# Two layers of attention and experts on eight cores: the norms' rows are loaded once and widened on TensorE, the spreading matrix is made on GpSimd, and some transfers and memsets change their place

## The chip, the cores and the metric

The kernel runs on all 8 cores of one Trainium2 chip, each with two of the 16 sequences of 256 tokens and all the weights. The cores don't talk to each other. The metric is the device time of the slowest core, in microseconds, as the median of several executions.

## What is computed

Two layers, each an attention and a mixture of experts on tokens of width 128, kept in f32 accuracy. Cut to what matters here:

```python
xn = layernorm(x)
# layer 0: attention with relative positions (16 heads of 8), and FFN 0
n  = layernorm(xn) * g1 + be1
x1 = xn + n + (n @ mix_w + mix_b)
n2 = layernorm(x1) * g2 + be2
ffn0 = x1 + sum of the best 2 of 8 experts: silu(n2 @ w1 + b1) @ w2 + b2
x  = x + attn0(xn) + ffn0
# layer 1: attention without positions, and a block with its own attention
xn = layernorm(x)
o1 = layernorm(xn + attn(xn)) * ln1_g + ln1_b
acc = sum of the best 2 of 8 experts: gelu(o1 @ We1 + be1) @ We2 + be2
x  = x + attn1(xn) + layernorm(o1 + acc) * ln2_g + ln2_b
```

## The kernel before

A core's data are two batches (the two sequences), each as 2 tiles of 128 tokens. Every engine runs a list of steps written out by hand (ORDER), in that order, and waits with semaphores. So a wait of one step holds up every later step of that engine. Names are "what.number". There are six attentions: 0 and 1 are the first layer's (one per batch), 2 and 4 those of the second layer's block, 3 and 5 the second layer's own, for batch 0, 0, 1, 1.

The loads are issued by two queues. SyncE's (SP) gives out X of batch 0, Wq, mix_w, five rows of biases and gains, far, toep, X of batch 1, router weights and then the experts. ScalarE's gives out eye, Wk, cols (per-partition columns of biases), spread, Wv and const. The five rows (L0_attn_bv, L0_attn_bo, L0_ffn_g1, L0_ffn_be1, L0_ffn_mix_b) are wanted on all 128 partitions, so one DMA reads them 128 times (`partition_broadcast`).

The start, by engine (L is a line of the kernel):

- VectorE (DVE): var_x.0 (L1211 to L1216: statistics, mean and variance, variance plus epsilon), norm_x.0 (L1223), the same for n1, then bias0.0 (adds two of the rows, L1206), take_v.0 (adds the row bv to the values), q_low.0 and k_low.0 (L1265), var_x.1, mask_spread.0 to .3 (L1250), add_mix.0, q_low.1, partial_max.0 (L1276 and L1283) and so on.
- GpSimd (POOL): memsets, root.0 (L715, a power of -0.5), copy_wk.0, root.1, far.0 (waits for far and toep), spread_copy.0, gain_n1.0 (multiplies and adds two rows, L721 and L723), place.0 (L771 and L775: it sets vz, the padded values of the second layer, to 0 with ones in a column), mask.0, mask.1 (L741), half_b1.0, root.2.
- TensorE (PE): fill.10 (ten products whose result isn't used, L945), turn_x.0 (transposes, L840), fill.2, q.0 (L856), v.0 (L848, waits for Wv), k.0, turn_n1.0, k.1, q.1, spread.0 (L872) and so on. A fill keeps TensorE busy.
- ScalarE (ACT): copy_wq.0, take_x.0 (L522), high_q.0 and high_k.0 (L535), and so on.

In the middle, batch 0's second norm is var_x.2 on DVE, root.6 on GpSimd, norm_x.2 on DVE, then turn_x.2 and qk.2 on TensorE. On GpSimd root.6 stands behind shift.13 (L751). On DVE there stand behind norm_x.2: router.1, bias1.2, divide.4, compare.1, low.2, partial_max.28.

In the second layer q and k are kept as a high and a low half of f32. high (ScalarE, L612 or L615) and low (DVE, L1332 or L1336) write them to `halves`; put (SP) sends both at once to DRAM (by_head), 512 KB, when low is done; copies (SP, L485) bring them back in six DMAs in another layout, four of high halves and two of low ones; GpSimd's clear has zeroed the target before. Then TensorE computes most.n (L1017) for the maxima. Ahead of most.16, the first of attention 4, stand fill.4, up.33, turn_values.15, qk.5 and fill.5 (L1102).

At the end, for each batch: var_acc (DVE), a root (GpSimd), norm_acc (DVE: normalise L1223, multiply by ln2_g L1502, add the rest and store to X L1504), then the store. add_o.5 (L1206) adds the last attention's output.

Of the kernel before, what the change touches and what calls it, by code (L numbers as in the profile page):

```python
# [12 lines left out]
B, L, D = 2, 256, 128  # L13
# [70 lines left out]
        put.2 copies.2 put.3 copies.3 maxima.2 maxima.3 put.4 copies.4 put.5 copies.5 maxima.4 maxima.5 store.0 store.1  # L84
    """,
    "tensor": """
        fill.10 turn_x.0 fill.2 q.0 v.0 k.0 turn_n1.0 k.1 q.1 spread.0 spread.1 fill.3 spread.2 fill.1 spread.3 fill.1
# [32 lines left out]
        copy_wq.0 take_x.0 high_q.0 high_k.0 take_n1.0 high_k.1 high_q.1 exp.0 exp.1 take_x.1 take_hid.0 take_values.0  # L120
# [44 lines left out]
        var_acc.2 norm_acc.2 add.24 add.25 add.26 add.27 add_b2.3 add.28 divide.23 add.29 add.30 add.31 var_acc.3  # L165
        add_o.5 norm_acc.3
    """,
    "gpsimd": """
        root.0 copy_wk.0 root.1 far.0 spread_copy.0 gain_n1.0 place.0 mask.0 mask.1 half_b1.0 root.2 mask.2 shift.0
        shift.1 root.3 root.4 mask.3 shift.2 shift.3 gain_n1.1 shift.4 root.5 shift.5 mask.4 shift.6 clear.2 mask.5  # L170
        shift.7 shift.8 mask.6 shift.9 shift.10 mask.7 shift.11 shift.12 shift.13 root.6 clear.3 shift.14 shift.15
# [36 lines left out]
def build(nc, a, out):  # L208
# [4 lines left out]
    with ctx:  # L213
# [6 lines left out]
        def signal(name, per=1):  # L220
# [15 lines left out]
        spread_once = sb("spread_once", [2 * GD, GH * P])  # L236
# [84 lines left out]
        x0_loaded, x1_loaded, eye_loaded, spread_loaded, const_loaded, cols_loaded, wq_loaded, wk_loaded, wv_loaded, wo_loaded = (  # L321
            semaphore(n) for n in ("x0_loaded", "x1_loaded", "eye_loaded", "spread_loaded", "const_loaded", "cols_loaded", "wq_loaded", "wk_loaded",
# [8 lines left out]
        vz_ready, zero_ready, wq_ready, wk_ready = (semaphore(n) for n in ("vz_ready", "zero_ready", "wq_ready", "wk_ready"))  # L331
        by_head = nc.dram_tensor("by_head", (4, P, 2, 2, L), f32).ap()
# [28 lines left out]
        halves_out = signal("halves_out", 16)  # L361
# [1236 lines left out]
```

## Time and profile before

| what | us |
|---|---|
| median of 3 runs | 281.33 |
| lowest, highest | 280.44, 281.67 |
| profiled execution | 282.46 |
| its span on the slowest core (5) | 280.7 |
| spans of the cores | 276.3 to 280.7 |
| busy: PE, DVE, ACT, GpSimd | 257.7, 189.9, 157.8, 62.2 |

The profile is of one execution, and its page is of the slowest core; the trace has all eight. A span goes from the first to the last instruction of a core. "PEclk" or the granted clock is the share of TensorE's full speed, 2.4 GHz, that it was given; the lower of its two levels is 1.2 GHz. In a timeline a row may hold several like instructions (x4), and a product of f32 counts as two. "[1.52 <-DMA ...]" is idle time of the engine ahead of the row, and what ended it.

### The profile page before, as it was taken

The numbers are of one execution on the slowest core, as the hardware profiler recorded it, in microseconds if no ns is written. First come the engines' busy times: TensorE is split into PE (matmuls) and PEld (weight loads), VectorE is DVE, ScalarE is ACT, GpSimd is POOL, SyncE is SP. The second block draws the span as 40 slices with busy tenths as digits, with TensorE's granted clock in tenths as the row PEclk, the third lists the DMA queues.
The fourth block names the chain that finished last, engine by engine and source line by source line (L and its number), as shares of the span: only waits on it lengthen the run. The fifth ranks groups of instructions, "written<-read, shape, count | busy, mean of one in ns | idle before, by whom it ended". The sixth has DMA issues, their size and how long they took to land.

```text
span 280.7 us, 6295 instructions; the slowest of 8 cores (276.3 to 280.7 us)
## 1 busy us (share of the span) xinstructions
PE 257.7 (92%) x2387; PEld 216.9 (77%) x2387; DVE 189.9 (68%) x474; ACT 157.8 (56%) x309; POOL 62.2 (22%) x70
## 2 busy tenths in 40 slices
PE   6478799999999989999999999989999999999991
PEld 4367678898978879868887876777788777989990
DVE  3388998997877668798999963458887114264224
ACT  2140258472742654768427687992335999992530
POOL 6276551341552332051000020400000003000000
PEclk9889799999999999999999999999999999999998
DMA  4889898000000000045100000131300000000000
GB/s 97 251 225 278 150 289 262 2 2 0 1 2 2 0 2 0 2 154 164 60 2 19 2 21 0 77 116 75 112 4 19 21 2 2 2 0 19 4 0 19
DMA packets 13516, 17.27 MB, mean 62 GB/s; under 512 B 2016, under 2 KB 8560, under 8 KB 13488
## 3 DMA queue, kind: packets, MB, share of 16 engines
q1 hardware_dynamic: 12688, 16.50, 20.5%
q10 hardware_dynamic: 800, 0.39, 0.5%
q8 instruction: 19, 0.31, 0.5%
q14 instruction: 9, 0.07, 0.1%
HBM read 14.00 MB, written 2.36 MB: 58 GB/s over the span
## 4 chain that ended last, share of the span: by engine, by line
PE 73%; DVE 10%; DMA 6%; ACT 4%; issue 3%; SPq 1%; POOL 1%; ACTq 1%; DVEq 0%; POOLq 0%
PE up_bank L1065 13%; PE down_bank L1084 10%; PE value_bank L1084 9%; PE score L1065 6%; PE score L916 5%; PE value_bank L983 4%; DMA wv<-in_L_attn_Wv 3%; PE small L848 3%; PE score L1017 3%; PE score L957 3%; PE value_bank L976 3%; PE score L1031 2%; PE score L903 2%; DVE pm L1276 2%; PE small L840 2%
## 5 line engine op out<-in xcount | busy, mean ns | idle before, releaser
L593 ACT ACTIVATE probs<-score 128x1024 f32<-128x1024 f32 x48 | 47.7, 1023 | 17.8 <-PE score L957 13.7
L1065 PE MATMUL up_bank<-hidT,w 128*128 128x256 f32 x176 | 46.9, 389 | 0.8 <-ACT half_up L568 0.4
L1316 DVE TENSOR_REDUCE most<-score 128x4 f32<-128x1024 f32 x32 | 38.1, 1221 | 5.3 <-PE score L1017 3.8
L715 POOL TENSOR_TENSOR rstd<-ve,half 128x2 f32<-128x2 f32 x12 | 8.6, 720 | 148.6 <-DVE ve L1216 148.5
L568 ACT ACTIVATE half_up<-up_bank,half_b 128x256 f32<-128x256 f32 x64 | 26.9, 474 | 24.4 <-PE up_bank L1065 22.1
L1065 PEld LDWEIGHTS up_bank<-hidT,w 128*128 128x128 f32 x176 | 30.2, 190 | 6.3 <-ACT half_up L568 1.8
L1084 PE MATMUL down_bank<-w,hT 128*128 128x128 f32 x256 | 32.9, 277 | 0.0
L1084 PE MATMUL value_bank<-w,hT 128*128 128x128 f32 x256 | 32.8, 277 | 0.0
L1084 PEld LDWEIGHTS down_bank<-w,hT 128*128 128x128 f32 x256 | 31.1, 192 | 1.5 <-issue 0.2
L1084 PEld LDWEIGHTS value_bank<-w,hT 128*128 128x128 f32 x256 | 30.9, 192 | 1.1
L1395 DVE SCALAR_TENSOR_TENSOR hT<-tanh_up,half_up 128x512 f32<-128x512 f32 x32 | 22.4, 705 | 3.7 <-ACT tanh_up L576 2.9
L1276 DVE TRANSPOSE_TENSOR_REDUCE pm<-score 128x16 f32<-128x512 f32 x32 | 22.1, 704 | 3.8 <-PE score L916 1.9
L751 POOL TENSOR_TENSOR shift<-nm,const 16x512 fp32r<-16x512 f32 x16 | 17.2, 1078 | 32.6 <-DVE nm L1289 32.3
L916 PE MATMUL score<-qx,toep 128*128 128x128 f32 x168 | 22.7, 275 | 0.0
L576 ACT ACTIVATE tanh_up<-half_up 128x512 f32<-128x512 f32 x32 | 20.2, 632 | 1.0
L916 PEld LDWEIGHTS score<-qx,toep 128*128 128x128 f32 x168 | 20.8, 191 | 0.0
L570 ACT ACTIVATE hT<-up_bank,b 128x256 f32<-128x256 f32 x24 | 10.0, 470 | 17.1 <-PE up_bank L1065 17.1
L1065 PE MATMUL score<-hidT,w 128*128 128x256 f32 x80 | 19.0, 381 | 0.0
L741 POOL TENSOR_TENSOR qm<-qs,const 128x1024 fp32r<-128x1024 f32 x8 | 16.0, 2003 | 9.6 <-PE score L916 9.2
L570 ACT ACTIVATE hT<-score,b 128x256 f32<-128x256 f32 x40 | 15.9, 485 | 3.9 <-PE score L1065 3.9
L983 PE MATMUL value_bank<-probs,vz 128*32 128x128 f32 x512 | 17.3, 276 | 0.2 <-DVEq L1419 0.2
L1065 PEld LDWEIGHTS score<-hidT,w 128*128 128x128 f32 x80 | 14.5, 191 | 1.8 <-issue 0.2
(174 smaller groups left out, 415.0 us busy)
## 6 DMA issues: line engine op xcount, KB each, us to landing
w<-in_L_ffn_w SPq DMA_DIRECT2D x2, 1024.0 KB, 11.5
w<-in_L_ffn_We SPq DMA_DIRECT2D x2, 1024.0 KB, 12.0
by_head<-halves SPq DMA_DIRECT2D x4, 512.0 KB, 2.9
ks<-by_head SPq DMA_DIRECT2D x12, 128.0 KB, 2.7
qs<-by_head SPq DMA_DIRECT2D x12, 128.0 KB, 2.7
qs<-mostT SPq DMA_DIRECT2D x4, 128.0 KB, 2.6
rows<-in_rows SPq DMA_DIRECT2D x1, 448.0 KB, 6.4
rows<-in_rows SPq DMA_DIRECT2D x1, 320.0 KB, 9.5
```

The source lines that it names most:

```text
L568: last = act.activation(half_up[:, i % 2, ft % 2, :], src, ACT.Identity, scale=0.5, bias=half_b1[:, at])
L570: last = act.activation(hT[:, e % HIDDEN, ft, :], src, ACT.Gelu, bias=b1[:, 1, at])
L576: act.activation(tanh_up[:, i % 2, :, :], half_up[:, i % 2, :, :], ACT.Tanh).then_inc(tanh_done.sem, 1)
L593: act.activation(probs[:, x % KEPT, :], src[:, :], ACT.Exp, scale=SCALE).then_inc(probs_ready.sem, 1)
L751: pool.tensor_tensor(shift[0:16, k % 2, :, :], nm[:, k % 2, :].unsqueeze(1).broadcast_to((16, 16, 32)), const[0:16, EYE16:EYE16 + 16].unsq ...
L916: last = pe.matmul(view[:, :, m * RHO:(m + 1) * RHO], toep[:, at:at + P], qx[:, s // T % 2, :, l0:l0 + RHO], start=False, stop=True, skip_ ...
L983: last = pe.matmul(values_out[GD * n:GD * (n + 1), 0:P], vz[:, att % 2, kb, u, PAIR * (z % G) + e, :], p[:, at:at + P], start=u == kb == 0 ...
L1065: last = pe.matmul(hidden_bank(i)[:, (ft % 2) * L:(ft % 2 + 1) * L], w1[:, layer_of(f), e, ft * P:(ft + 1) * P], hidT[:, f % B, :], start= ...
L1084: last = pe.matmul(down_out[place][:, t * D:(t + 1) * D], hT[:, e % HIDDEN, ft, t * P:(t + 1) * P], w2[:, layer_of(f), e, ft, :], start=ft ...
L1276: last = v.tensor_reduce(pm[:, k % 2, kb * 16:(kb + 1) * 16], score_of(("scores", k))[:, kb * UH * U:(kb + 1) * UH * U].rearrange("p (b c) ...
L1316: v.tensor_reduce(most[:, att % 2, :, PAIR * jp:PAIR * jp + PAIR, g].rearrange("p t e -> p e t"), score_of(("most", m)).rearrange("p (e t ...
L1395: v.scalar_tensor_tensor(hT[:, e % HIDDEN, 2 * pair:2 * pair + 2, :], tanh_up[:, i % 2, :, :], 1.0, half_up[:, i % 2, :, :], ALU.add, ALU. ...
```

## The change

The five rows are loaded once, as 2.5 KB on one partition (rows_once), and two f32 products with a column of ones (widen_rows.0, in the place of fill.2) bring them to all partitions in PSUM; ScalarE copies them to SBUF (take_rows.0). Who waited for the DMA of rows now waits for rows_ready. cols moves from ScalarE's queue to SP's. The spreading matrix is no longer loaded: spread_copy.0 makes it from eye in two copies, and stands right behind copy_wk.0. On GpSimd mask.0 moves ahead of gain_n1.0, and place.0 to behind shift.13. put and copies are split into high and low parts with their own semaphores. norm_acc becomes centre_acc, (acc - mean) * ln2_g, which doesn't need the root, and then times the root plus the rest.

```diff
 "tensor":
-        fill.10 turn_x.0 fill.2 q.0 v.0 k.0 turn_n1.0 k.1 q.1 spread.0 spread.1 fill.3 spread.2 fill.1 spread.3 fill.1
+        fill.9 turn_x.0 widen_rows.0 q.0 v.0 k.0 turn_n1.0 k.1 q.1 spread.0 spread.1 fill.3 spread.2 fill.1 spread.3 fill.1
 "scalar":
-        copy_wq.0 take_x.0 high_q.0 high_k.0 take_n1.0 high_k.1 high_q.1 exp.0 exp.1 take_x.1 take_hid.0 take_values.0
+        copy_wq.0 take_x.0 take_rows.0 high_q.0 high_k.0 take_n1.0 high_k.1 high_q.1 exp.0 exp.1 take_x.1 take_hid.0 take_values.0
 "vector":
-        var_acc.2 norm_acc.2 add.24 add.25 add.26 add.27 add_b2.3 add.28 divide.23 add.29 add.30 add.31 var_acc.3
-        add_o.5 norm_acc.3
+        var_acc.2 centre_acc.2 norm_acc.2 add.24 add.25 add.26 add.27 add_b2.3 add.28 divide.23 add.29 add.30 add.31 var_acc.3
+        centre_acc.3 add_o.5 norm_acc.3
 "gpsimd":
-        root.0 copy_wk.0 root.1 far.0 spread_copy.0 gain_n1.0 place.0 mask.0 mask.1 half_b1.0 root.2 mask.2 shift.0
+        root.0 copy_wk.0 spread_copy.0 root.1 far.0 mask.0 gain_n1.0 mask.1 half_b1.0 root.2 mask.2 shift.0
...
-        shift.7 shift.8 mask.6 shift.9 shift.10 mask.7 shift.11 shift.12 shift.13 root.6 clear.3 shift.14 shift.15
+        shift.7 shift.8 mask.6 shift.9 shift.10 mask.7 shift.11 shift.12 shift.13 place.0 root.6 clear.3 shift.14 shift.15
 loads of SP:
+            load(sp, cols_loaded, cols[:, :], a["cols"])
+            load(sp, rows_loaded, rows_once[:, :], a["rows"][0:FIRST_ROWS].rearrange("(o r) d -> o (r d)", o=1))
             load(sp, mix_loaded, mixw[:, :], a["L0_ffn_mix_w"])
-            load(sp, rows_loaded, rows[:, 0:FIRST_ROWS, :], a["rows"][0:FIRST_ROWS].partition_broadcast(P))
 loads of ScalarE:
-            load(act, cols_loaded, cols[:, :], a["cols"])
-            load(act, spread_loaded, spread_once[:, :], a["spread"])
 sync:
-            def put(att):
-                sp.wait_ge(qk_low.sem, qk_low.at(att - 2, 1))
-                sp.dma_start(by_head[att - 2], halves[:, :, :, :].bitcast(f32)).then_inc(halves_out.sem, 16)
+            def put(att, part, made, out_):
+                sp.wait_ge(made.sem, made.at(att - 2, 1))
+                sp.dma_start(by_head[att - 2, :, :, part, :], halves[:, :, part, :].bitcast(f32)).then_inc(out_.sem, 16)
+            def copies(att, own, out_):
+                if own == 0:
+                    sp.wait_ge(cleared.sem, cleared.at(att - 2, 1))
+                    if att > 2:
+                        sp.wait_ge(copies_landed.sem, copies_landed.at(att - 2, 0))
+                sp.wait_ge(out_.sem, out_.at(att - 2, 16))
                 for parts, which, kinds in ((ks, 1, (0, 0, 1)), (qs, 0, (0, 1, 0))):
                     for r, part in enumerate(kinds):
+                        if part == own:
...
 tensor:
+                elif what == "widen_rows":
+                    pe.wait_ge(rows_loaded, counts[rows_loaded])
+                    one = ones[0:1, :].bitcast(f32)
+                    pe.matmul(score[0][:, 512:1024], one, rows_once[:, 0:4 * D], start=True, stop=True)
+                    pe.matmul(down_bank[:, 0:D], one, rows_once[:, 4 * D:], start=True, stop=True).then_inc(rows_widened, 1)
 scalar:
+                elif what == "take_rows":
+                    act.wait_ge(rows_widened, 1)
+                    act.activation(rows[:, 0:4, :], score[0][:, 512:1024].rearrange("p (r d) -> p r d", r=4), ACT.Copy)
+                    act.activation(rows[:, 4, :], down_bank[:, 0:D], ACT.Copy).then_inc(rows_ready, 1)
 gpsimd, spread_copy:
-                    pool.wait_ge(spread_loaded, counts[spread_loaded])
-                    pool.tensor_copy(spread[0:2 * GD, :, :], spread_once[:, :].rearrange("p (h c) -> p h c", h=GH)
-                                     ).then_inc(spread_ready, 1)
+                    pool.wait_ge(eye_loaded, counts[eye_loaded])
+                    for half_ in range(2):
+                        own = slice(half_ * GD, (half_ + 1) * GD)
+                        pool.tensor_copy(spread[own, :, :].rearrange("p h (r d) -> p h r d", d=HD),
+                                         eye[own, own].rearrange("p (h d) -> p h d", d=HD).unsqueeze(2).broadcast_to(
+                                             (GD, GH, RHO, HD))).then_inc(spread_ready, 1)
+                        pool.wait_ge(spread_ready, half_ + 1)
 vector:
             def low(att):
                 v.wait_ge(qk_high.sem, qk_high.at(att - 2, 1))
+                if att > 2:
+                    v.wait_ge(lows_out.sem, lows_out.at(att - 2, 0))
...
+                elif what == "centre_acc":
+                    g = rows[:, ROWS.index("L1_ffn_ln2_g"), :]
+                    for t in range(T):
+                        last = v.scalar_tensor_tensor(n1[:, b, t, :], acc[:, b, t, :], mv[:, t, 0:1], g, ALU.subtract, ALU.mult)
+                    link(last)
                 elif what == "norm_acc":
-                    link(norm(tiles(acc[:, b]), n1[:, b]))
-                    link(v.tensor_tensor(n1[:, b], n1[:, b], row("L1_ffn_ln2_g"), ALU.mult))
-                    v.tensor_tensor(batch(i), res[:, b], n1[:, b], ALU.add).then_inc(out_ready.sem, 1)
+                    done[rstd_ready] += 1
+                    v.wait_ge(rstd_ready, done[rstd_ready])
+                    for t in range(T):
+                        last = v.scalar_tensor_tensor(batch(i)[:, t, :], n1[:, b, t, :], rstd[:, t:t + 1], res[:, b, t, :],
+                                                      ALU.mult, ALU.add)
+                    last.then_inc(out_ready.sem, 1)
```

## Rows read from the trace of the kernel before

**Rows 1.** the page: the span's row, and the chain's shares by engine

```profile
span 280.7 us, 6295 instructions; the slowest of 8 cores (276.3 to 280.7 us)
...
PE 73%; DVE 10%; DMA 6%; ACT 4%; issue 3%; SPq 1%; POOL 1%; ACTq 1%; DVEq 0%; POOLq 0%
```

**Rows 2.** chain that ended last, core 5, first 50 us: start us, length us, what

```profile
2.78 9.38 DMA wv<-in_L_attn_Wv
```

**Rows 3.** timeline of core 5, first 30 us: start, length, engine, line, [idle before <-releaser]

```profile
6.86 0.71 PE L945 MATMUL score<-shift,ones 128*128 128x512 f32 x2
...
7.43 0.17 DVE L1216 TENSOR_SCALAR ve<-mv 128x2 f32<-128x2 f32 x1
...
7.67 1.10 PE L856 MATMUL score<-xT,wq 128*128 128x256 f32 x4
...
12.21 1.05 PE L848 MATMUL small<-wv,xT 128*128 128x128 f32 x4 [3.43 <-DMA wv<-in_L_attn_Wv]
...
17.16 1.80 POOL L771 MEMSET vz<- 128x2048 f32 x1
...
17.70 1.28 DVE L1216 TENSOR_SCALAR ve<-mv 128x2 f32<-128x2 f32 x1
...
19.02 0.36 POOL L775 MEMSET vz<- 128x32 f32 x2
```

**Rows 4.** timeline of core 4, which has the shortest span, first 30 us

```profile
8.68 0.61 PE L848 MATMUL small<-wv,xT 128*128 128x128 f32 x4
...
21.09 1.31 DVE L1276 TRANSPOSE_TENSOR_REDUCE pm<-score 128x16 f32<-128x512 f32 x2 [0.81 <-PE score L916]
```

**Rows 5.** timeline of core 0, first 13 us

```profile
10.20 0.71 PE L848 MATMUL small<-wv,xT 128*128 128x128 f32 x4 [1.35 <-DMA wv<-in_L_attn_Wv]
```

**Rows 6.** DMA issues of core 5, first 30 us: queue, count, KB, median us to landing

```profile
rows<-in_rows SPq DMA_DIRECT2D x1, 320.0 KB, 9.5
...
mixw<-in_L_ffn_mix_w SPq DMA_DIRECT2D x1, 64.0 KB, 5.1
...
cols<-in_cols ACTq DMA_DIRECT2D x1, 8.0 KB, 6.7
```

**Rows 7.** a window of 2 us, core 5: busy us by engine, PEclk, DMA share, GB/s

```profile
12.00:14.00 2.00, 1.79 (x7) 1.62 (x8) 1.04 (x4) 0.00 (x0) 1.25 (x3) 0.61 1.06 363
```

**Rows 8.** timeline of core 5 around 112 us

```profile
113.05 0.81 PE L957 MATMUL score<-shift,ones 128*128 128x512 f32 x2
113.33 0.60 DVE L1223 TENSOR_SCALAR xn<-X,mv,rstd 128x128 f32<-128x128 f32 x2
...
118.40 0.69 DVE L1332 TENSOR_TENSOR halves<-small,halves 128x512 fp32r<-128x512 f32 x1 [0.80 <-ACT halves L612]
```

**Rows 9.** the same subtraction on core 4, from its timeline

```profile
110.28 0.81 PE L957 MATMUL score<-shift,ones 128*128 128x512 f32 x2
```

**Rows 10.** the same subtraction on core 0, from its timeline

```profile
111.90 0.81 PE L957 MATMUL score<-shift,ones 128*128 128x512 f32 x2
```

**Rows 11.** timeline of core 5, 174 to 194 us

```profile
177.24 0.62 ACT L612 ACTIVATE halves<-small 128x512 fp32r<-128x512 f32 x1
...
178.92 0.33 SPq L476 DMA_DIRECT2D by_head<-halves  x1
...
190.02 0.51 PE L1017 MATMUL score<-ks,qs 32*128 32x256 f32 x8 [1.52 <-DMA qs<-by_head]
```

**Rows 12.** timeline of core 6, the same product as the last of rows 11

```profile
187.89 0.51 PE L1017 MATMUL score<-ks,qs 32*128 32x256 f32 x8 [1.91 <-DMA qs<-by_head]
```

**Rows 13.** timeline of core 5, the end

```profile
275.80 0.69 POOL L715 TENSOR_TENSOR rstd<-ve,half 128x2 f32<-128x2 f32 x1 [22.92 <-DVE ve L1216]
276.53 0.60 DVE L1223 TENSOR_SCALAR n<-acc,mv,rstd 128x128 f32<-128x128 f32 x2 [0.55 <-POOL rstd L715]
...
277.62 0.42 DVE L1504 TENSOR_TENSOR X<-res,n 128x256 f32<-128x256 f32 x1
```

**Rows 14.** timeline of core 5 at 56 us, another root

```profile
56.11 1.01 POOL L715 TENSOR_TENSOR rstd<-ve,half 128x2 f32<-128x2 f32 x1 [3.06 <-DVE ve L1216]
```

More of the change, by code:

```diff
@@ L83 @@
     "sync": """
-        put.2 copies.2 put.3 copies.3 maxima.2 maxima.3 put.4 copies.4 put.5 copies.5 maxima.4 maxima.5 store.0 store.1
+        put_high.2 put_low.2 copies_high.2 copies_low.2 put_high.3 put_low.3 copies_high.3 copies_low.3 maxima.2 maxima.3 put_high.4 put_low.4 copies_high.4 copies_low.4 put_high.5 put_low.5 copies_high.5 copies_low.5 maxima.4 maxima.5 store.0 store.1
     """,
     "tensor": """
-        fill.10 turn_x.0 fill.2 q.0 v.0 k.0 turn_n1.0 k.1 q.1 spread.0 spread.1 fill.3 spread.2 fill.1 spread.3 fill.1
+        fill.9 turn_x.0 widen_rows.0 q.0 v.0 k.0 turn_n1.0 k.1 q.1 spread.0 spread.1 fill.3 spread.2 fill.1 spread.3 fill.1
         mix.0 fill.2 scores.0 scores.1 spread.4 scores.2 scores.3 turn_max.0 spread.5 turn_max.1 spread.6 subtract.0
@@ L360, in build @@
         copies_landed, maxima_landed = signal("copies_landed", 16 * SPREAD_COPIES), signal("maxima_landed", 16)
-        halves_out = signal("halves_out", 16)
+        highs_out, lows_out = signal("highs_out", 16), signal("lows_out", 16)
         most_done, most_taken, most_split, most_turned, mostT_out = (
@@ L471, in _ @@
             y = out.rearrange("b (t p) d -> b p t d", p=P)
-            def put(att):
-                sp.wait_ge(qk_low.sem, qk_low.at(att - 2, 1))
-                sp.dma_start(by_head[att - 2], halves[:, :, :, :].bitcast(f32)).then_inc(halves_out.sem, 16)
-            def copies(att):
-                sp.wait_ge(cleared.sem, cleared.at(att - 2, 1))
-                sp.wait_ge(halves_out.sem, halves_out.at(att - 2, 16))
+            def put(att, part, made, out_):
[7 more added lines that the diff above has]
+                sp.wait_ge(out_.sem, out_.at(att - 2, 16))
                 for parts, which, kinds in ((ks, 1, (0, 0, 1)), (qs, 0, (0, 1, 0))):
                     for r, part in enumerate(kinds):
-                        src = by_head[att - 2, :, which, part, :].rearrange("(m g) t -> m g t", g=G)
-                        sp.dma_start(parts[r::PARTS, att % 2, :, :].bitcast(f32), src).then_inc(copies_landed.sem, 16)
+                        if part == own:
+                            src = by_head[att - 2, :, which, part, :].rearrange("(m g) t -> m g t", g=G)
+                            sp.dma_start(parts[r::PARTS, att % 2, :, :].bitcast(f32), src).then_inc(copies_landed.sem, 16)
             def maxima(att):
@@ L498, in _ @@
             for what, i in work("sync"):
-                if what == "put":
-                    put(i)
-                elif what == "copies":
-                    copies(i)
+                if what == "put_high":
+                    put(i, 0, qk_high, highs_out)
+                elif what == "put_low":
+                    put(i, 1, qk_low, lows_out)
+                elif what == "copies_high":
+                    copies(i, 0, highs_out)
+                elif what == "copies_low":
+                    copies(i, 1, lows_out)
                 elif what == "maxima":
@@ L608, in high @@
                 if att > 2:
-                    act.wait_ge(halves_out.sem, halves_out.at(att - 2, 0))
+                    act.wait_ge(highs_out.sem, highs_out.at(att - 2, 0))
                 if WEIGHTS_OF[att] == 2:
@@ L1123, in _ @@
                     if i == 0:
-                        pe.wait_ge(spread_ready, 1)
+                        pe.wait_ge(spread_ready, 2)
+                        pe.wait_ge(rows_ready, 1)
                         pe.wait_ge(zero_ready, 1)
@@ L1534, in constants @@
     return c
-def spreads():
-    import numpy as np
-    row, col = np.arange(2 * GD)[:, None] % GD, np.arange(P)[None, :] % HD
-    return np.concatenate([row == h * HD + col for h in range(GH)], axis=1).astype(np.float32)
 def kernel(**inputs):
@@ L1550 @@
     arrays = {"const": constants(), "rows": np.stack([np.asarray(inputs[n]) for n in ROWS]),
-              "eye": np.eye(P, dtype=np.float32), "spread": spreads()}
+              "eye": np.eye(P, dtype=np.float32)}
     dist = np.asarray(inputs["L0_attn_dist_emb"])
```

14 lines of the change are left out of this document (7 added, 7 removed).

## The prediction, made before the changed kernel was run

> **What bounds the kernel now.** I read the spans of the eight cores first, then the chain that ended last, then the timelines of single cores at the places where that chain is not on TensorE. The metric is the slowest core, and the cores lie 4.4 us apart, 276.3 to 280.7 [rows 1]. The chain is TensorE for 73% of the span; DVE has 10% and DMA 6% [rows 1]. TensorE does the same work after the change, so what can move is the time in which it waits or runs at its low clock. Four places matter.
>
> At the start the slowest core, core 5, waits 9.38 us on its chain for the value weights wv [rows 2]. They are the fifth load of ScalarE's queue, behind eye, Wk, cols and spread, and share the DMA engines with a 320 KB broadcast of the five rows that took 9.5 us to land [rows 6]. The first product with wv begins at 12.21 on core 5, at 8.68 on core 4 and at 10.20 on core 0 [rows 3 to 5]. After the idle TensorE's granted clock is 0.61 of full between 12 and 14 us [rows 7]: it spends most of that stretch at its lower level, 1.2 GHz, having been idle for 3.43 us before the product.
>
> A second wait comes at 17.70: a DVE operation on 128x2 numbers takes 1.28 us and ends with GpSimd's 1.80 us memset of vz [rows 3]. The third is at 190.02, where the product most.16 waits 1.52 us for copies of the halves [rows 11]; on core 6 it is 1.91 [rows 12]. The fourth is the end, where only DVE and GpSimd work.
>
> **The change part by part.** The profiled execution took 282.46 us, 280.7 of span and 1.76 around it. That is 1.13 above the median of 281.33, because single executions differ in how late the slowest core's loads are. The sum is made against 282.46 and not lowered by 1.13: late loads are what the change takes away.
>
> *Early loads.* The broadcast (320 KB) and spread (128 KB) go, and 2.5 KB of rows come. wv becomes ScalarE's third load. I expect it before 8 us on all cores; then the start of core 5 is like core 4's, 3.53 earlier (12.21 - 8.68). How much of that lasts is read at a later product, the subtraction of unit 13: 113.05 on core 5 and 110.28 on core 4 [rows 8, 9], so 2.77 of 3.53 is left, 0.8 of it. On core 0, 1.52 at the start is 1.62 later (111.90) [rows 5, 10]. I take **-2.8**, with -1.5 and -3.5 as ends.
>
> *Widening on TensorE.* Two f32 products of 512 and 128 columns take the place of two fills that took 0.71 and began at 6.86; q.0 began at 7.67 and did 512 columns in 1.10 [rows 3]. By columns the widening is at most 1.10 x 640/512 = 1.38, so q.0 starts by 8.24, at most 0.57 late; with the pipeline's end counted once I take +0.4. ScalarE's two new copies (128x512 and 128x128 out of PSUM) run beside q.0, which high_q.0 has to wait for anyway; bias0.0, take_v.0 and gain_n1.0 now wait for them, not for the broadcast. The nine fills instead of ten end before the transpose and cost nothing. Behind the new wait of TensorE for the rows stands everything (a rival, below).
>
> *spread and place.* Making spread from eye is two copies on GpSimd, just before root.1. The input is there early; the trace has no 32-partition form, and its one copy was of the same 512 columns. GpSimd is idle then, so this is 0 (up to +0.3). Moving place.0 (memsets of vz, 1.80 and 0.36, 17.16 to 19.38, 2.2 us in all) out of the start removes 1.28 - 0.17 = 1.11 of stall at 17.70 (0.17 is what the same operation took at 7.43) [rows 3]. But mask.0 moves ahead of gain_n1.0 and now runs at about the time of that operation; I keep 0.3 for it: -0.8. On core 4 DVE then waits 0.81 for the first scores [rows 4], which TensorE computes at the low clock after an idle stretch caused by this stall; with the stretch shorter I take -0.8 (0 if the clock falls anyway). Together with the widening -1.2 at the start; times 0.8, **-1.0** (0 to -1.7).
>
> *place.0 in its new place.* It stands after shift.13 and ahead of root.6. Norm_x.2, which waits for that root, began at 113.33 [rows 8]. Now 2.2 us of memsets are in front. Behind norm_x.2 on DVE are router.1, bias1.2, divide.4, compare.1 and low.2, and TensorE waits at turn_x.2. DVE had slack: it sat 0.80 idle before low.2 [rows 8]. 2.1 - 0.8 leaves **+1.3**. Ends: 0 if later slack absorbs it, +2.2 if none does. Silu.17, which stands ahead of norm_x.2, ends before the memset does, stalled or not.
>
> *Separate transfers.* put_high can start when high.4 ends (177.86) instead of after low.4 (178.92) [rows 11], and the four high copies leave before the low ones. The last low copy goes out about 1.5 to 2 us earlier, against a wait of 1.52 on this core and 1.91 on core 6 [rows 11, 12]. What is late next is TensorE itself, which has fills until 188.50. **-1.4** (0 to -1.9). In the other layers' attentions TensorE doesn't wait for copies now; the added waits (copies of the attention before landed, lows_out on DVE) are long over. maxima stands behind them on SP's queue and its data comes later still.
>
> *The end.* Before: the root ends at 276.49, norm takes 0.60 and then a product and the sum, 0.42, which is over at 278.04 [rows 13]. After: centring (two operations of 128x128, 0.60 by norm's row) runs beside the root, then add_o.5 (128x256 like the sum, 0.42), which used to run beside it, then two operations of 0.60. The root starts at 275.80 on numbers of an operation that has just ended, so from about 275.70: 0.60 + 0.42 + 0.60 and three gaps of some 0.07 end at 277.53, so **-0.5** (-0.2 to -0.6).
> Centring has two inputs in SBUF and runs beside a root that reads SBUF; a root at 56 us with such DVE work beside it took 1.01 instead of 0.69 [rows 14, 13], which would put it at 276.8, still ahead of its use at 276.9. The Trainium skill ("SBUF — State Buffer", Who interferes with whom) says that such a DVE instruction contends with a GpSimd instruction that reads SBUF, and the one issued second is blocked whole; by that rule the root could end up to 0.6 late, and the gain would be 0.3.
>
> *Between cores.* With core 5 cured another is slowest. Core 0 keeps 1.62 - 0.8 x 1.52 = 0.4 that no start wait explains, and eight cores have eight chances: **+0.6** (0 to 1.6).
>
> Sum: -2.8 - 1.0 + 1.3 - 1.4 - 0.5 + 0.6 = -3.8; 282.46 - 3.8 = **278.7 us**.
>
> **The rivals.**
> *Better (276.2).* The memsets at 112 us are absorbed by slack (0 instead of +1.3), and the start's gain is the full 3.5 plus 1.2: -3.5 - 1.2 - 1.4 - 0.5 + 0.3 = -6.3. For it: core 0 passed on its whole delay [rows 5, 10]. Against: the chain from 113 us runs through low.2 and the maxima behind it.
> *A wait for another (280.7).* The memsets cost their full 2.2, and the start keeps only its 2.8 because TensorE's clock falls there as before: -2.8 + 2.2 - 1.4 - 0.5 + 0.6 = -1.9, so 280.6 to 280.7. Much the same comes out if the rows land as late as cols did, 6.7 us after issue [rows 6]: issued at 2.19, at 8.9, 1.8 after TensorE asks; times 0.8 that is 1.4 more, 280.1.
> *Slower (283.1).* The one transfer of rows stands on TensorE's path ahead of q.0; before, rows were wanted only behind it. If it lands as late on one of eight cores as the old broadcast (2.19 + 9.5 = 11.7), q.0 starts at 13.1 and the product with wv at 14.2, 2.0 later than now; the start's term becomes +1.6 instead of -2.8: 283.1. It decides from a landing at about 11.2. Against: its neighbour in SP's queue, mixw with 25 times the bytes, took 5.1 [rows 6], thus 7.3, hardly after the 7.1 at which TensorE asks.
> The Trainium skill ("DMA: Bandwidth & Descriptors", Anatomy of one DMA) puts the fixed cost of a DMA at about 2.0 us; by that estimate the rows are there at 4.2 and neither of these two waits exists. The rows of the trace (5.1 and 6.7 for small neighbours) say more.
> *The change doesn't do what it says:* wv late for another reason than the removed loads. Then only the other terms act, -1.0, about 281.4; against it, wv landed first on the cores whose queue drained first [rows 4, 5]. It is counted with the second rival.
>
> **How the numbers follow.** Forecast 0.55, better 0.13, wait for another 0.22, slower 0.10. About 0.5% is what a measurement of this kernel can tell from no change, so the bounds are 279.9 and 282.7. Forecast and better are faster: 0.68. Same 0.22, slower 0.10. The range goes from 275.5, just under the better case, to 281.7, above the third; what is left out is the slower case and the outer part of the better one.
>
> **What would show it.** Right: the first product with wv behind q.0 without a wait on all cores, and spans within 3 us of each other; the operation at 17.70 back at 0.17; norm_x.2 about 2 us later after var_x.2, and DVE idle before it; no wait of most.16 for DMA; centring beside the last root. Wrong: TensorE idle ahead of the widening with the rows as releaser (the small transfer is not fast), a low clock at 12 to 20 us as before, or no trace of the memsets at the next maxima.

## The result, and the profile after

| | kernel before | changed kernel |
|---|---|---|
| median of 22 runs each, us | 281.5 | 280.02 |
| lowest, highest | 279.92, 315.54 | 279.07, 281.83 |
| profiled execution, us | 282.46 | 279.95 |
| its span on the slowest core | 280.7 (core 5) | 278.2 (core 2) |

The ratio is 0.9951, with a 95% interval of 0.9931 to 0.997: the change is worth 1.4 us, and the forecast was 278.7. (The highest run of before is a disturbed one and is not in the ratio.) The sign was right and the size was not: of the 3.8 us forecast against the profiled execution, 2.51 came, and of the 2.8 us against the median 1.4. The page of the slowest core, as in [rows 1], with the DMA row of the split transfers:

```profile
span 278.2 us, 6308 instructions; the slowest of 8 cores (275.7 to 278.2 us)
...
PE 77%; DVE 9%; ACT 5%; POOL 3%; issue 3%; DMA 1%; DVEq 0%; POOLq 0%; ACTq 0%
...
by_head<-halves SPq DMA_DIRECT2D x8, 256.0 KB, 2.5
```

DMA has left the chain, 6% to 1%. The eight cores fall into two groups: 0, 3, 6 and 7 end at 275.7 to 276.0, and 1, 2, 4 and 5 at 277.3 to 278.2. They part in the first 23 us, and it begins in the first 12. Core 2, timeline (start, length, engine, line, [idle before <-releaser]):

```profile
3.43 2.36 PE L961 MATMUL score<-shift,ones 128*128 128x512 f32 x6
...
5.47 1.39 DVE L1246 TENSOR_SCALAR xn<-X,mv,rstd 128x128 f32<-128x128 f32 x2 [0.90 <-POOL rstd L728]
...
6.17 1.27 POOL L817 CAST spread<-eye 32x512 fp32r<-32x512 f32 x2
...
7.01 0.41 PE L856 MATMUL small<-eye,xn 128*128 128x128 f32 x2 [1.22 <-DVE xn L1246]
7.35 1.12 PE L1182 MATMUL score<-rows_once,ones 1*128 1x512 f32 x2
...
8.31 0.38 PE L1183 MATMUL down_bank<-rows_once,ones 1*128 1x128 f32 x2
...
8.62 2.08 PE L872 MATMUL score<-xT,wq 128*128 128x256 f32 x4
...
10.49 1.06 PE L864 MATMUL small<-wv,xT 128*128 128x128 f32 x4
```

Core 0, timeline, the same two products:

```profile
8.59 1.13 PE L872 MATMUL score<-xT,wq 128*128 128x256 f32 x4
...
9.55 0.61 PE L864 MATMUL small<-wv,xT 128*128 128x128 f32 x4
```

Core 2, windows of 2 us (busy us by engine, PEclk, DMA share, GB/s), to stand beside [rows 7]:

```profile
8.00:10.00 2.00, 2.00 (x7) 1.43 (x6) 1.22 (x3) 0.77 (x2) 1.70 (x3) 0.65 0.98 295
10.00:12.00 2.00, 2.00 (x8) 1.76 (x7) 1.05 (x4) 0.84 (x2) 0.00 (x0) 0.50 0.97 291
```

Nobody waits for wv any more: the value product (L864) has no idle time before it, where core 5 had 3.43 [rows 3]. But q.0 takes 2.08 us on cores 1, 2, 4 and 5, nearly twice the 1.10 of [rows 3]. On core 2 TensorE's granted clock is 0.65 and then 0.50 of full, its lower level of 1.2 GHz, while it is busy without a break. Core 0 starts q.0 at the same time and takes 1.13. Ahead of the transposes TensorE was idle for 1.22 us on core 2: the fills had ended at 5.8, 3.43 + 2.36 (on core 0 at 6.2, as its last two took 0.63 us each and those of core 2 about 0.4), and norm_x.0 took 1.39 instead of 0.97, because spread_copy.0 now runs beside it. On cores 1 and 5 the widening itself takes twice as long; the record of the clock shows nothing of it there. Core 1, timeline, and its window:

```profile
7.70 2.07 PE L1182 MATMUL score<-rows_once,ones 1*128 1x512 f32 x2
...
10.13 2.07 PE L872 MATMUL score<-xT,wq 128*128 128x256 f32 x4
```

```profile
8.00:10.00 2.00, 2.00 (x4) 0.85 (x3) 1.12 (x3) 0.19 (x1) 1.69 (x3) 1.00 0.41 57
```

The nine fills of core 1 and, below, of core 2 (shortest, median and longest in ns, first and last start in us):

```profile
L961 PE MATMUL score<-shift,ones x9: 628/628/763, 2.0 to 5.6; 128*128 128x512 f32 x9
...
L961 PE MATMUL score<-shift,ones x9: 387/628/763, 2.0 to 5.4; 128*128 128x512 f32 x9
```

A fill takes 0.40 us at 17.39 on core 2, where the granted clock is 1.00, and 0.63 at 16.74 on core 2 of the kernel before, where it is 0.55 between 16 and 18 us. So by the lengths of the products there are two kinds of slow q.0. On cores 2 and 4 the clock had risen by the last fills and fell again at q.0. On cores 1 and 5 it had not yet risen: no fill is under 0.63, and the transposes take 0.66 instead of core 0's 0.41. The record of the clock doesn't show this second kind. Cores 3 and 6 lose the clock one step later, in k.0 (1.91 instead of 1.03), and are quick all the same.

Core 2, the slowest, is level with core 3 at TensorE at 13.6 us (q.1 begins at 13.63 and 13.57). But DVE is late: k_low.0 began at 13.69 and 13.23, and the 128x2 operation behind it takes 0.71 on core 2, beside gain_n1.0 (15.40 to 16.13), and 0.22 on core 3. So spread.2 comes 0.9 later, after 1.26 us of idle time, and the clock falls a second time. Core 2, timeline and windows, then core 3, timeline:

```profile
17.08 0.47 PE L888 MATMUL small<-qs,spread 128*128 128x256 f32 x2 [1.26 <-DVEq L1223]
...
22.63 1.31 DVE L1299 TRANSPOSE_TENSOR_REDUCE pm<-score 128x16 f32<-128x512 f32 x2 [0.93 <-PE score L932]
```

```profile
18.00:20.00 2.00, 1.92 (x9) 1.53 (x10) 1.34 (x3) 0.00 (x0) 1.83 (x3) 0.71 1.00 318
20.00:22.00 2.00, 2.00 (x10) 1.90 (x9) 1.51 (x4) 0.00 (x0) 0.09 (x1) 0.50 0.99 283
```

```profile
16.14 0.47 PE L888 MATMUL small<-qs,spread 128*128 128x256 f32 x2 [0.36 <-DVEq L1223]
...
20.46 1.32 DVE L1299 TRANSPOSE_TENSOR_REDUCE pm<-score 128x16 f32<-128x512 f32 x2
```

The first score maximum is 2.2 us later on core 2 than on core 3.

At the subtraction of unit 13 ([rows 8 to 10]: 110.28 to 113.05) the four quick cores are at 109.36 to 109.64, the four others at 110.96 to 111.88. Core 2, timeline, 14 to 18 us and 111 to 119 us:

```profile
13.43 1.89 POOL L754 TENSOR_TENSOR qm<-qs,const 128x1024 fp32r<-128x1024 f32 x1 [3.54 <-DVE qs L1288]
...
15.45 0.71 DVE L1239 TENSOR_SCALAR ve<-mv 128x2 f32<-128x2 f32 x1
...
111.05 1.81 POOL L784 MEMSET vz<- 128x2048 f32 x1
...
111.88 0.81 PE L973 MATMUL score<-shift,ones 128*128 128x512 f32 x2
...
113.36 0.69 POOL L728 TENSOR_TENSOR rstd<-ve,half 128x2 f32<-128x2 f32 x1
114.08 0.60 DVE L1246 TENSOR_SCALAR xn<-X,mv,rstd 128x128 f32<-128x128 f32 x2 [1.83 <-POOL rstd L728]
...
114.79 0.41 PE L856 MATMUL small<-eye,xn 128*128 128x128 f32 x2 [0.72 <-issue]
...
118.40 0.69 DVE L1357 TENSOR_TENSOR halves<-small,halves 128x512 fp32r<-128x512 f32 x1
```

norm_x.2 waits 1.83 us for the root behind the memset, TensorE 0.72, and the 0.80 of idle time before low.2 [rows 8] is used up. From the subtraction to most.0 it is 18.26 to 18.32 us on the eight cores after, 17.33 to 17.36 before: 0.93 for place.0.

Core 2, timeline, the transfers of attention 4 and its first product, then the end:

```profile
177.64 1.59 SPq L478 DMA_DIRECT2D by_head<-halves  x2
...
180.24 1.21 SPq L492 DMA_DIRECT2D ks<-by_head  x2
...
188.55 0.52 PE L1033 MATMUL score<-ks,qs 32*128 32x256 f32 x8
...
274.09 0.61 DVE L1528 SCALAR_TENSOR_TENSOR n<-acc,mv,rows 128x128 f32<-128x128 f32 x2
274.33 0.69 POOL L728 TENSOR_TENSOR rstd<-ve,half 128x2 f32<-128x2 f32 x1 [22.91 <-DVE ve L1239]
274.74 0.42 DVE L1229 TENSOR_TENSOR res<-res,small 128x256 f32<-128x256 f32 x1
275.30 0.61 DVE L1534 SCALAR_TENSOR_TENSOR X<-n,rstd,res 128x128 f32<-128x128 f32 x2
```

most.16 waits for no DMA on any core [rows 11, 12]. Centring runs beside the root, which still takes 0.69; from the root's start to the end of the last sum it is 1.58 us after (274.33 to 275.91) and 2.24 before [rows 13].

### The profile page after: what moved, and what is told of

Same layout as the page of the kernel before. It is cut to its first block, busy times and chain, and to the rows that moved or that the text cites. A ratio compares the mean times of both kernels' runs of the same rounds, so it can differ in the third digit from the quotient of the medians.

```text
span 278.2 us, 6308 instructions; the slowest of 8 cores (275.7 to 278.2 us)
## 1 busy us (share of the span) xinstructions
PE 259.4 (93%) x2388; PEld 218.9 (79%) x2388; DVE 189.4 (68%) x474; ACT 158.7 (57%) x311; POOL 62.8 (23%) x71
## 3 DMA queue, kind: packets, MB, share of 16 engines
HBM read 13.54 MB, written 2.36 MB: 57 GB/s over the span
## 4 chain that ended last, share of the span: by engine, by line
PE 77%; DVE 9%; ACT 5%; POOL 3%; issue 3%; DMA 1%; DVEq 0%; POOLq 0%; ACTq 0%
PE up_bank L1081 13%; PE down_bank L1100 10%; PE value_bank L1100 9%; PE score L1081 6%; PE score L932 5%; PE value_bank L999 5%; PE small L864 3%; PE score L1033 3%; PE score L1047 3%; PE score L919 2%; PE value_bank L992 2%; PE score L973 2%; PE small L856 2%; ACT half_up L577 2%; PE small L872 1%
## 5 line engine op out<-in xcount | busy, mean ns | idle before, releaser
L932 PE MATMUL score<-qx,toep 128*128 128x128 f32 x168 | 24.0, 286 | 0.0
L932 PEld LDWEIGHTS score<-qx,toep 128*128 128x128 f32 x168 | 22.2, 203 | 0.0
```

Of the source, the lines that this page charges most:

```text
L932: last = pe.matmul(view[:, :, m * RHO:(m + 1) * RHO], toep[:, at:at + P], qx[:, s // T % 2, :, l0:l0 + RHO], start=False, stop=True, skip_ ...
```

## The experiments

Each kernel is compared with the kernel before on its own chip. "Slow q.0" counts the cores of the profiled execution on which q.0 took over 1.3 us. The theory: TensorE's clock falls in the idle time ahead of the first transposes and behind it, in the widening, and that ate the early loads. Rivals: place.0 in its new place costs the rest; TensorE's new work ahead of q.0 is itself too much.

**More fills ahead of the transposes.**

```diff
-        fill.9 turn_x.0 widen_rows.0 q.0
+        fill.12 turn_x.0 widen_rows.0 q.0
```

> The changed kernel with 12 fills instead of 9 ahead of the first transpose. In the changed kernel's trace TensorE stands idle for 0.8 to 1.3 us before that transpose, and then q.0 takes 2.08 us on four of the eight cores and 1.13 on the others, with the granted clock at its lower level where the trace shows it. Theory A, the shorter fill and the gap leave the clock low at the start: q.0 takes 1.1 on nearly all cores and begins by 8.7, the cores' spans come together at 275.4 to 276.5, time 278.3 to 278.8, thus 1.2 to 1.7 below the changed kernel's 280.0. Theory B, the low clock comes from the products with one row of weights (the widening) whatever stands ahead of them: as the changed kernel, 279.8 to 280.2, q.0 still 2.08 on several cores.

Ratio 0.9896 (0.9841 to 0.9952), no slow q.0, all spans 274.6 to 275.7. Core 2, timeline and window:

```profile
3.43 3.63 PE L961 MATMUL score<-shift,ones 128*128 128x512 f32 x9
...
8.51 1.13 PE L872 MATMUL score<-xT,wq 128*128 128x256 f32 x4
```

```profile
8.00:10.00 2.00, 2.00 (x12) 1.58 (x11) 1.33 (x3) 1.02 (x3) 1.63 (x3) 1.00 0.81 162
```

Three more products that compute nothing keep the clock at 1.00, and the slowest core ends at 275.7 instead of 278.2. The interval overlaps the changed kernel's (0.9931 to 0.997), so it is the cores of the profiled execution that show the clock as the missing gain; in two other executions of this kernel one core still ended at 277.5 and 278.5.

**spread_copy.0 behind far.0, as before.**

```diff
-        root.0 copy_wk.0 spread_copy.0 root.1 far.0 mask.0
+        root.0 copy_wk.0 root.1 far.0 spread_copy.0 mask.0
```

> The changed kernel with spread_copy.0 back behind far.0, where it stood before. In the changed kernel norm_x.0's two operations took 1.39 us with the two copies of spread beside them, and 0.97 before. Theory: GpSimd's copies hold up norm_x.0, which delays everything by 0.4 and lengthens TensorE's idle time ahead of the first transpose. Then norm_x.0 takes 0.97, the transpose comes at 6.6 instead of 7.0, fewer cores fall to the low clock, time 279.0 to 279.6. Rival: the delay is of no use to anyone, since the widening and the fills' end set q.0: 279.9 to 280.2.

Ratio 0.9895 (0.9853 to 0.9937). norm_x.0 is back at 0.97, the idle time ahead of the transposes falls from a mean of 0.93 to 0.55, and three q.0 are slow instead of four (2.08, 1.67, 1.48). So the collision with GpSimd is a part of it. In its old place spread_copy.0 lengthens another operation of DVE, though a less early one: the second addition of a row takes 0.71 instead of 0.43.

**The widening behind v.0.**

```diff
-        fill.9 turn_x.0 widen_rows.0 q.0 v.0 k.0
+        fill.9 turn_x.0 fill.2 q.0 v.0 widen_rows.0 k.0
-        take_x.0 take_rows.0 high_q.0 high_k.0
+        take_x.0 high_q.0 take_rows.0 high_k.0
```

> The changed kernel with the widening behind v.0 and a fill of two back ahead of q.0; take_rows.0 behind high_q.0 on ScalarE. Theory C, the widening in front of q.0 is what costs (1.4 us at the high clock, 2.4 at the low one): q.0 begins at about 8.0 instead of 8.6 to 10.1, spans 275.5 to 277, time 278.8 to 279.4. If only the clock matters (theory A), the fills of 512 columns may lift it as they did before the change, and the result is the same or better; then it shows q.0 at 1.1 on all cores. If the rows' arrival in DVE is what counts, bias0.0 and take_v.0 come 1 us later and nothing is gained: 280.

Ratio 0.9993 (0.9965 to 1.0021). q.0 takes 1.10 on seven cores, but all that is lost again. The rows now come late, and on five of the seven the clock is low behind the widening: k.1 takes 1.67 to 1.91 there and 1.03 on cores 0 and 3, which end at 277.5. Core 5, timeline:

```profile
13.42 0.43 DVE L1229 TENSOR_TENSOR res<-X,rows 128x256 f32<-128x256 f32 x1 [3.48 <-ACT rows L671]
```

DVE waits 3.48 us for them here, where q.0 was slow, and 1.66 on core 0. This later place is worse than the one it has.

**place.0 behind root.6.**

```diff
-        shift.13 place.0 root.6 clear.3
+        shift.13 root.6 place.0 clear.3
```

> The changed kernel with place.0 (the memsets of vz) behind root.6 instead of ahead of it. GpSimd then sits idle for 6 us before clear.3, long enough for the memsets' 2.2. Theory: ahead of root.6 they delay norm_x.2 by 2.1 and the rest by 0.9 (from the subtraction of unit 13 to most.0 17.35 us before the change, 18.28 after it). Behind it that distance is 17.4 again and the time 279.0 to 279.3. Rival: slack takes the delay up later, or the memsets then hold up other DVE work (norm_x.2, bias1.2): 279.8 to 280.1.

Ratio 0.9888 (0.9845 to 0.9931), with four slow q.0 still. From the subtraction to most.0 it is 17.44 to 17.49, 0.8 less than after. Core 2, timeline:

```profile
112.02 0.69 POOL L728 TENSOR_TENSOR rstd<-ve,half 128x2 f32<-128x2 f32 x1 [0.17 <-DVE ve L1239]
...
112.76 1.80 POOL L784 MEMSET vz<- 128x2048 f32 x1
113.02 1.70 DVE L1246 TENSOR_SCALAR xn<-X,mv,rstd 128x128 f32<-128x128 f32 x2
```

The memset costs less behind the root though it now runs beside norm_x.2, which takes 1.70 instead of 0.60. Four q.0 are slow all the same, so this doesn't replace the clock as a cause; in the ratio the two gains don't add up (below).

**The changed kernel again, on the chip of the next three.**

> The changed kernel unchanged, beside the others on the same chip. Expected 0.995 of the kernel before, with some cores whose q.0 takes 2.08 us and first score maximum comes at 21 to 23 us, and others at 19.7.

Ratio 0.994 (0.9912 to 0.9968); seven slow q.0, and only core 3 is at 275.9. On five of the seven the transposes take 0.66 already. Which cores are slow is left to each execution; that some are was so in both profiled ones.

**The broadcast back** (no widening, fill.10 and fill.2, spread_copy.0 behind far.0; all else as changed).

```diff
-        fill.9 turn_x.0 widen_rows.0 q.0
+        fill.10 turn_x.0 fill.2 q.0
-            load(sp, rows_loaded, rows_once[:, :], a["rows"][0:FIRST_ROWS].rearrange("(o r) d -> o (r d)", o=1))
             load(sp, mix_loaded, mixw[:, :], a["L0_ffn_mix_w"])
+            load(sp, rows_loaded, rows[:, 0:FIRST_ROWS, :], a["rows"][0:FIRST_ROWS].partition_broadcast(P))
```

> The changed kernel without the widening: the five rows come by the broadcast of 320 KB behind mixw as before, TensorE has fill.10 and fill.2 as before, spread is made from eye behind far.0, cols is on SyncE's queue. Theory A (the widening itself and the clock that falls with it are what keeps the start's gain small): q.0 starts by 8.1 and takes 1.10 on nearly all cores, the value product comes right behind it, the first maximum by 19.7, and the kernel is at about 0.989 of the kernel before, like the one with more fills. Rival (the broadcast was itself the late load): the additions of rows on VectorE wait for it until 10 to 11 us on some cores, the first maximum comes 1 to 2 us later there, and the kernel is at 0.995 or above.

Ratio 0.9896 (0.9866 to 0.9927). No slow q.0, and the value product comes right behind q.0 (8.48 to 8.94) on all cores, with the 320 KB broadcast in place. So it was spread's 128 KB and cols ahead of wv that had made it late, not the rows. What the broadcast costs is seen on core 7, timeline:

```profile
10.01 0.42 DVE L1228 TENSOR_TENSOR res<-X,rows 128x256 f32<-128x256 f32 x1 [1.03 <-DMA rows<-in_rows]
...
14.30 1.90 DVE L1238 TENSOR_SCALAR ve<-mv 128x2 f32<-128x2 f32 x1
```

It ends at 277.3, the seven others at 273.8 to 275.7. Against the changed kernel beside it (0.994) it is 0.4% lower, but that is the widening and the place of spread_copy.0 together: with spread_copy.0 back and the widening kept it was 0.9895 on another chip, the same.

**Separate transfers alone, on the kernel before.**

```diff
-        put.2 copies.2 put.3 copies.3
+        put_high.2 put_low.2 copies_high.2 copies_low.2 put_high.3 put_low.3 copies_high.3 copies_low.3
...
```

> The kernel before with nothing but the separate transfers of high and low parts. The prediction had -1.4 us for them (0 to -1.9): the 0 to 1.9 us of waiting ahead of most.16 goes on every core, most.16 begins 58.0 to 58.4 after most.0, and the kernel is 0.3 to 0.5% faster. Rival (what is late next takes it back: other products behind the copies, or the fills ahead of them): no wait, and still within 0.2% of the kernel before.

Ratio 0.9964 (0.994 to 0.9987), so 1.0 us. From most.0 to the end every core takes 148.65 to 148.75 us; before it was 148.67 on the one core without a wait and up to 150.74 on the others. The whole wait goes, and nothing takes its place.

**Products over one partition, on the kernel before.**

```diff
-        fill.10 turn_x.0 fill.2 q.0
+        fill.10 turn_x.0 thin.0 q.0
...
+                if what == "thin":
+                    one = ones[0:1, :].bitcast(f32)
+                    row_of = shift[0:1, 1, :, :].rearrange("p a b -> p (a b)").bitcast(f32)
+                    pe.matmul(score[1][:, 512:1024], one, row_of[:, 0:512], start=True, stop=True)
+                    pe.matmul(score[1][:, 512:640], one, row_of[:, 0:128], start=True, stop=True)
```

> The kernel before with one step of TensorE replaced: instead of fill.2 ahead of q.0 (two products over 128 partitions) two f32 products over one partition, of 512 and 128 columns, of the same form and time as the widening. No load, wait or other engine changes. Theory (products over one partition don't hold the clock, however short the gap ahead of the transposes): the granted clock falls to the lower level between 8 and 10 us on several cores and q.0 takes 1.5 to 2.1 us there instead of 1.10. Rival (only the longer idle time ahead of the transposes takes the clock): q.0 takes 1.10 to 1.13 on all cores. The time is within 0.3% of the kernel before by the rival, 0 to 0.6% above it by the theory.

Ratio 1.0052 (1.0019 to 1.0086): slower by 1.5 us, with one slow q.0. Core 0, timeline:

```profile
7.33 2.07 PE L1096 MATMUL score<-shift,ones 1*128 1x512 f32 x2
...
9.76 2.08 PE L856 MATMUL score<-xT,wq 128*128 128x256 f32 x4
```

By themselves these products go with a slow q.0 on one core of eight, not on several (its transposes took 0.66, so the clock had not risen): the theory as I had put it is too strong. But q.0 doesn't show everything. On cores 1, 2 and 4 the value product then waited 1.34, 1.09 and 0.60 us for wv, and k.0 behind it took 1.91; cores 0 and 6 of the kernel before waited 1.35 and 1.64 and k.0 took 1.03. On the other seven cores q.0 starts at 8.05 to 8.72 instead of 7.6 to 8.1, the widening's plain price.

**place.0 alone moved, on the kernel before.**

```diff
-        gain_n1.0 place.0 mask.0
+        gain_n1.0 mask.0
-        shift.13 root.6 clear.3
+        shift.13 root.6 place.0 clear.3
```

> The kernel before with place.0 behind root.6 instead of behind gain_n1.0, and mask.0 so right behind gain_n1.0. The prediction took 1.1 less stall of the operation at 17.7 us and 0.3 for mask.0, -0.8 at the start, and 1.3 for place.0 ahead of root.6, which is not the case here. By the prediction's term the kernel is 0.8 x 0.8 = 0.6 us faster. Rival (mask.0, which is as long as the memset, stalls the same operation for 1.4 to 1.9 us as the memset did): gain 0.3 or less, though mask.0 is over 2.2 us earlier.

Ratio 1.0005 (0.9972 to 1.0037): nothing. Core 0, timeline:

```profile
15.27 3.86 POOL L741 TENSOR_TENSOR qm<-qs,const 128x1024 fp32r<-128x1024 f32 x2
...
15.52 1.67 DVE L1216 TENSOR_SCALAR ve<-mv 128x2 f32<-128x2 f32 x1
```

The two masks follow at once, and the first stalls the same DVE operation for 1.5 us, as the memset did for 1.1 [rows 3].

**The centring alone, on the kernel before** (with the two steps' code of the change).

```diff
-        var_acc.2 norm_acc.2 add.24
+        var_acc.2 centre_acc.2 norm_acc.2 add.24
-        add_o.5 norm_acc.3
+        centre_acc.3 add_o.5 norm_acc.3
```

> The kernel before with the centring beside the root alone (centre_acc, norm_acc). By the prediction's term 0.5 us faster (0.2 to 0.6), by the trace of the changed kernel 0.65; a ratio of 0.998. Rival (the root beside DVE's work takes 1.0 instead of 0.69 and the gain is 0.3): the last root shows 1.0 in the trace.

Ratio 0.9979 (0.995 to 1.0008), which doesn't exclude nothing. The trace does: on core 5 the chain from the root's start to the last sum's end is 1.59 us, against 2.24 in [rows 13].

```profile
273.69 0.69 POOL L715 TENSOR_TENSOR rstd<-ve,half 128x2 f32<-128x2 f32 x1 [22.92 <-DVE ve L1216]
...
274.66 0.62 DVE L1509 SCALAR_TENSOR_TENSOR X<-n,rstd,res 128x128 f32<-128x128 f32 x2
```

**Together: fill.11, spread_copy.0 behind far.0, place.0 behind root.6.**

```diff
-        fill.9 turn_x.0
+        fill.11 turn_x.0
-        root.0 copy_wk.0 spread_copy.0 root.1 far.0 mask.0
+        root.0 copy_wk.0 root.1 far.0 spread_copy.0 mask.0
-        shift.13 place.0 root.6 clear.3
+        shift.13 root.6 place.0 clear.3
```

> The changed kernel with three of its steps put otherwise: fill.11 for fill.9, spread_copy.0 back behind far.0, place.0 behind root.6. Theory (the clock falls in the gap ahead of the first transposes, and place.0 ahead of root.6 costs 0.9): q.0 takes 1.13 on all eight cores, the first score maximum by 19.7 on all, most.0 about 17.5 after the last subtraction, spans of 274.5 to 275; 1.5% under the kernel before and about 0.5% under each of the three changed alone. Rival (the three gains are one and the same slack): no lower than the best of the three alone, 0.989 of the kernel before.

Ratio 0.9876 (0.9845 to 0.9907). Six cores of eight end at 274.0 to 274.7, but four q.0 are slow; two of these cores end at 277.0 and 277.1. Eleven fills leave a mean of 0.34 us idle. On these two cores the granted clock falls again from 18 us on (0.63 and 0.64, then 0.51), on the other two with a slow q.0 it doesn't, and they end at 274.7 and 274.5. So where the widening was quick, a slow q.0 costs little by itself; what it can set off at 18 us costs 2.5.

**The same with fill.12.**

```diff
-        fill.11 turn_x.0
+        fill.12 turn_x.0
```

> As the kernel with fill.11, spread_copy.0 behind far.0 and place.0 behind root.6, but with fill.12. Theory (the clock is lost in the widening and more fills ahead of it keep it): q.0 takes 1.13 on all eight cores where with fill.11 it took 2.0 on four; spans of 274 to 275 on all; 276.5 to 277.3 us, 0.983 of the kernel before. Rival (the extra fill delays the transposes by as much as it gives): the same as with fill.11, 0.988.

Ratio 0.9872 (0.9839 to 0.9906): no slow q.0, spans 274.4 to 275.8, and yet not told apart from fill.11. The two slowest cores end 1.5 us earlier and the other six 0.1 to 1.3 later. The rival has a part of the reason: the fills end at 6.8 to 7.5, so the transposes wait for them. Another part is GpSimd: on five cores spread_copy.0 now runs beside DVE's first addition of a row, which takes 0.59 to 0.87 instead of 0.41. And the three gains don't add up: each of the steps alone gave 0.9888 to 0.9896, all three 0.9872. Once more on the last chip:

> The kernel with fill.12, spread_copy.0 behind far.0 and place.0 behind root.6 again, beside the one with the broadcast. Theory (the widening with enough fills ahead of it costs TensorE 0.5 to 0.9 us and gives rows that are early on every core): q.0 1.13 on all eight, spans within 1.4 us of each other, 0.987. Against the broadcast's kernel: within 0.3%, because what the one has in clock and columns the other has in late rows. Rival (the widening is a plain gain once the clock is kept): 0.3% or more under the broadcast's kernel.

Ratio 0.9876 (0.9843 to 0.9909), no slow q.0. The kernel beside it, with the broadcast and place.0 behind root.6, differs from the broadcast's kernel by this:

```diff
-        shift.13 place.0 root.6 clear.3
+        shift.13 root.6 place.0 clear.3
```

> The kernel with the rows' broadcast put back, with place.0 behind root.6. Theory (place.0 ahead of root.6 costs 0.8 to 0.9 us in every variant; without the widening nothing takes the clock): 278.0 us, 0.986 of the kernel before, most.0 17.5 after the last subtraction, q.0 1.10 on all cores. Rival (the rows, which are late on one or two cores of eight in each execution, set the slowest core): most.0 comes as early, but the slowest core has a wait of 1 us or more for the rows and the kernel is at 0.989.

Ratio 0.986 (0.9817 to 0.9902), the lowest of all but not told apart from the other three. The widening brings nothing that these runs can show over the broadcast.

## Why the prediction missed

*Early loads: right in the effect, half right in the cause.* wv is there on all cores, but of the loads that the prediction blamed the 320 KB broadcast was not needed for that: with it in place wv is as early. TensorE never waited for the rows: the widening begins as the transposes end (7.35). The two rivals with a late landing fall. The landing of rows_once has no row of its own. (The estimate from the Trainium skill, "DMA: Bandwidth & Descriptors", Anatomy of one DMA, said the same, that these waits would not exist; the section gives its 2.0 us for transfers issued by GpSimd, and this one is issued by SyncE.) The size, as an estimate: the broadcast's kernel gained 1.04% with all but the widening. Of that the transfers alone have 0.36% and the centring 0.21%, and place.0 costs 0.93 us, 0.33%; this leaves 1.04 - 0.36 - 0.21 + 0.33 = 0.80%, 2.3 us. It holds the early loads, the cleared start and what differs between cores, for which the prediction had -2.8, 0.8 x (-0.8 - 0.8) = -1.3 and +0.6, together -3.5, of which 1.0 is the base (below).

*Widening and clock: the step that failed.* The prediction had "+0.4" for the widening on the ground that its columns are few, said that nine fills instead of ten "end before the transpose and cost nothing", and put spread_copy.0 at 0 since "GpSimd is idle then". All three touch the same 2 us. GpSimd was idle, but DVE beside it was not: norm_x.0 takes 0.42 more. That and the missing fill leave TensorE idle for 0.74 to 1.33 us, and then come 1.5 us of products over one partition where two fills had been. On the slowest core the start was forecast to reach the subtraction at 113.05 - 2.8 - 1.0 + 0.6 = 109.85; it came at 111.88, 2.0 later, when the quick cores came at 109.36 to 109.64. How the two go together is read from the slow q.0 of all profiled executions:

| ahead of q.0 | mean idle ahead of the transposes | slow q.0 |
|---|---|---|
| fills (before and five variants of it or with the broadcast) | 0.1 to 0.3 | 0 of 48 |
| fills (widening behind v.0) | 0.93 | 1 of 8 |
| one-partition products (fill.12 three times, thin products) | -0.2 to 0.1 | 1 of 32 |
| one-partition products (spread_copy.0 back; fill.11) | 0.55; 0.34 | 7 of 16 |
| one-partition products (changed kernel twice, place.0 moved) | 0.9 | 15 of 24 |

Ahead of q.0 neither the idle time nor the thin products does it alone on more than one core of eight; both in a row do, on most. In nine of the 15 the widening too had taken twice as long, so the clock had not risen; in the other six it had risen and fell. With a slow k.0 counted as well, the last row is 19 of 24, and the thin products alone, with waits for wv behind them, are 4 of 8. What it is in the one-partition products that does it isn't shown.

The prediction also took -0.8 for a clock that would fall less between 16 and 22 us. Before, the granted clock was at its lower level in a part of that stretch on five cores (0, 2, 3, 4 and 7); after, on core 2 alone. But core 2 is the slowest, and its DVE waits 0.93 us for the first scores, as core 4's had waited 0.81 [rows 4]. In the next profiled execution of the changed kernel it was cores 4 and 5.

*place.0.* +1.3 forecast, +0.93 measured; slack took somewhat more. The -0.8 from clearing the start was right for the stall itself: the operation takes 0.71 on core 2 and 0.17 to 0.44 on the others, against 1.28 to 1.62 before. But it isn't place.0 alone that does it: with only place.0 moved, the masks take the memset's place; in the changed kernel gain_n1.0 stands between them and the operation.

*Separate transfers* (-1.4; 1.0 alone, 1.6 from most.0 to the end against core 5) and *the end* (-0.5; -0.65 in the trace) were right. The Trainium skill ("SBUF — State Buffer", Who interferes with whom) would have had the root blocked by centring; the root took 0.69 as before, so the measurement decides against it here.

*The base.* I left the profiled 282.46 as it was and took the full 2.8 from its slowest core. The median lies 1.0 below it, so 1.0 of the forecast's gain (282.46 - 281.5) was an execution with an unlucky core, not the change. Against its own profile the change gave 2.51, against the median 1.4.

So the outcome, 280.02, lies between the forecast and the rival "a wait for another" (280.7), for half of its reason: the clock was low in the start, but from 8 us on or earlier and with the change's own new work, not from 12 as in [rows 7], and on the slowest core again from 18; the memsets' full 2.2 didn't come.

## What to carry to other kernels

A product that stands where a warm-up product stood must be judged by what it does to TensorE's clock, not by its columns: look at the length of the next product on all cores, and keep the idle time ahead closed. An idle engine is no free place if its neighbour is busy: GpSimd's copies, memsets and masks lengthened DVE's operations by 0.3 to 1.7 us, and it pays to put such work where DVE has only operations that nobody waits for. And when the metric is the slowest of eight cores, look at how many cores a cause strikes: the twelfth fill took 1.5 us off two cores and cost the other six 0.1 to 1.3.

## What was not expected of the hardware

TensorE's products took twice as long on cores 1 and 5 from the transposes on, 2.07 for the widening and 2.08 for q.0, while the granted clock stood at 1.00 in the record; a product's length tells more than that record. GpSimd's memset, which reads nothing, made a DVE operation with one input in SBUF take 1.70 instead of 0.60; the Trainium skill ("SBUF — State Buffer", Who interferes with whom) lists tensor_scalar among what can collide, and the trace agrees. And three more fills, which compute nothing, took 2.5 us off the slowest core's span in the profiled executions (278.2 to 275.7).
